# 32-row scores for one more head group, a third pair of score banks, last softmax sums inverted on ScalarE, and the last output in two column halves

### What is the reference?

```python
# end of the third block
attn = softmax(einsum('bhnd,bhmd->bhnm', q, k) * scale)
x = x + gate_msa * (out @ Wo)
xn = layer_norm(x) * (1 + scale_mlp) + shift_mlp
x = x + gate_mlp * (gelu(xn @ W1, approximate=False) @ W2)
# fourth block
h = _ln(x) * (s1 + 1.0) + sh1                                # norm 6
q = q * rsqrt(sum(q * q)) * sm;  k = k * rsqrt(sum(k * k))   # per head
attn = softmax(einsum('bhqd,bhkd->bhqk', q, k) + attn_bias)
x = x + (out @ proj_w.T + proj_b) * g1
h = _ln(x) * (s2 + 1.0) + sh2                                # norm 7
x = x + (gelu(h @ fc1_w.T + fc1_b, approximate=True) @ fc2_w.T + fc2_b) * g2
```

### Which lines change?

Group 1 of the second attention reads 32 rows of queries and keys, as group 0 did. For score pairs 32 to 47 three pairs of banks take turns. The first attention's last sums go through one wide product and Ln and Exp on ScalarE, in place of a narrow product, a reciprocal, a copy and a spreading product. The order between the attentions differs: the value products of batch 0 come after the MLP's first products, norm 5 of batch 1 comes between the two clamps, the squares of queries and keys are issued singly, and both first operands are rounded on VectorE. Four short filler products on zeros stand among the first scores. At the end, batch 1's last products, update and output go in two halves of 256 columns.

```diff
+        def score_set(m):
+            if m < 32:
+                return m % 2
+            return (m - 32) % 3 if m < 48 else (m + 1) % 2
         def score_pair(m):
-            return ps[:, (slice(4, 6), slice(2, 4))[m % 2], :]
+            first = (4, 2, 0)[score_set(m)]
+            return ps[:, first:first + 2, :]
...
+            x_ready(sp, NUP, 0)
+            sp.dma_start(out[:, 0, :], state[NUP % 2][:, 0, :]).then_inc(s_out, 16)
+            for c in range(2):
+                sp.wait_ge(s_x, 2 * NUP + c)
+                sp.dma_start(out[:, 1, c * HT:(c + 1) * HT], state[NUP % 2][:, 1, c * HT:(c + 1) * HT]).then_inc(s_out, 16)
...
+            def last_columns(c):
+                _, nb, _, w2, _, _, k = MLPS[3]
+                cols = slice(c * HT, (c + 1) * HT)
+                for j in range(nb):
+                    pe.wait_ge(s_hid, mlp_base[3] + nb + j + 1)
+                    last = mm(ps[:, (branch_bank(k, 1), 0)[c], cols], w(w2, j * P), hid[:, j, 1, cols], start=(j == 0), stop=(j == nb - 1))
+                last.then_inc(s_m2, 1)
...
-                        if e % 2 == 0 and m >= 2:
-                            pe.wait_ge(s["b_exp"], 2 * m - 2)
-                        rows = slice(SP * j, SP * (j + 1)) if i == 0 else slice(0, P)
-                        keys = keys_of(0, j) if i == 0 else kg[i % RING][:, j, :]
+                        users = [n for n in range(m) if score_set(n) == score_set(m)]
+                        if e % 2 == 0 and users:
+                            pe.wait_ge(s["b_exp"], 2 * users[-1] + 2)
+                        if e == 68:
+                            pe.wait_ge(att[1]["qf"], 4)
+                            pe.wait_ge(att[1]["v_ready"], TT * B)
+                        rows = slice(0, P) if i >= 2 else slice(SP * j, SP * (j + 1))
+                        keys = kg[i % RING][:, j, :] if i >= 2 else keys_of(i, j)
...
                     def between_attentions():
                         second = mlp_second(2)
+                        mlp_first(2, 0, 2)
+                        pe.wait_ge(s["b_exp"], NE)
+                        mlp_first(2, 0, 3)
                         for j in range(4):
                             last = second(0, j)
                         last.then_inc(s_m2, 1)
-                        turn_sums(NR - 1)
+                        spread_sums(NR - 1)
                         center(6, 0)
-                        spread(NR - 1)
                         variance(6, 0)
-                        project(1, 1).then_inc(att[a]["proj"], 1)
+                        project(1, 1).then_inc(att[0]["proj"], 1)
                         center(5, 1)
-                        queries_and_keys(0)
+                        query_or_key(0, 0)
                         variance(5, 1)
+                        query_or_key(0, 1)
                         for t in range(2):
                             block_sum(0, t)
+                        mlp_first(2, 1, 0)
+                        mlp_first(2, 1, 1)
+                        first_operand(1, 0)
+                        mlp_first(2, 1, 2)
+                        first_operand(1, 1)
+                        mlp_first(2, 1, 3)
                         l3_values(0)
-                        mlp_first(2, 1, 0)
-                        for t in range(2):
-                            first_operand(1, t)
-                        for j in range(1, 4):
-                            mlp_first(2, 1, j)
...
+                            if e in (3, 5, 7, 9):
+                                keep_warm(1, 7)
...
-                        for j in range(4):
-                            last = second(1, j)
-                        last.then_inc(s_m2, 1)
+                        for c in range(2):
+                            last_columns(c)
...
-                    for t in range(2):
-                        clamp(0, t)
+                    clamp(0, 0)
                     norm(5, 1)
+                    clamp(0, 1)
...
+                    def invert_last():
+                        act.wait_ge(att[0]["o_spread"], NR)
+                        A(junk[0][:], ps[:, spread_bank(0, NR - 1), :], ACT.Ln).then_inc(att[0]["o_log"], 1)
+                        act.wait_ge(att[0]["o_log"], NR - 1)
+                        act.wait_ge(att[0]["o_norm"], NR - 1)
+                        A(junk[1][:], junk[0][:], ACT.Exp, scale=-1.0).then_inc(att[0]["o_rec"], 1)
...
-                    hidden(2, 1, 0)
-                    first_operand(1)
-                    for j in range(1, 4):
+                    for j in range(4):
                         hidden(2, 1, j)
```

More of the change, by code:

```diff
@@ L57 @@
 NUP = 7
+HT = T // 2
 NO_BIAS = (3, 4)
@@ L204, in build @@
                 "stage0", "stage1", "stage2", "b_raw", "b_exp", "pv", "o_copied", "o_spread",
-                "o_norm") + (("o_sum", "o_inv", "o_wide") if a != 1 else ()) + (("bias_exp", "dv_biased") if a == 2 else
+                "o_norm") + (("bias_exp", "dv_biased", "o_sum", "o_inv", "o_wide") if a == 2 else
                              ("o_log", "o_rec", "mrow_in0", "mrow_in1", "a_score", "a_max", "nm_hi", "nm_lo", "m_turned", "m_row"))})
@@ L211, in build @@
                     "qkv", "rot", "hi", "lo", "split_w0", "split_w1", "selected", "selected_hi", "first", "v_mm", "v_ready",
-                    "proj", "qf") + (("b1_out", "b1_rot") if a == 0 else ("qsum", "t1", "t2", "nrm", "ln", "q_hi"))}
+                    "proj", "qf") + (("b1_out", "b1_rot") if a == 0 else ("qsum", "t1", "t2", "nrm", "ln", "first_hi"))}
         BOUNDED = 2
@@ L262, in spread_bank @@
             if v == 0 and r >= NR - 2:
-                return (2 * BANKS, 0)[r - NR + 2]
+                return (2 * BANKS, 1)[r - NR + 2]
             return slot_bank(v, "spread", r) if r < NR - 1 else 2 * BANKS
         def branch_bank(k, b):
-            return {(3, 0): 3, (3, 1): 3, (4, 0): 2, (4, 1): 0, (5, 0): 0, (5, 1): 3, (6, 0): 2, (6, 1): 3}.get((k, b), b)
+            return {(3, 0): 3, (3, 1): 3, (4, 0): 2, (4, 1): 0, (5, 0): 0, (5, 1): 5, (6, 0): 4, (6, 1): 5}.get((k, b), b)
         def center_bank(n, b):
@@ L280, in first_bank @@
             if m == 3:
-                return (0, 1, 4, 5)[c % 4]
+                return c % 4
             return (6, 4, 5, 0, 1, 7, 0, 1)[c] if m == 2 else 4 + c % 4
@@ L409, in _ @@
                     by_bound(sp, groups)
[L410 to L413, removed]
+            x_ready(sp, NUP, 0)
[3 more added lines that the diff above has]
+                sp.dma_start(out[:, 1, c * HT:(c + 1) * HT], state[NUP % 2][:, 1, c * HT:(c + 1) * HT]).then_inc(s_out, 16)
+            sp.wait_ge(s_out, 48)
         @block.tensor
@@ L505, in first_operand, with query_or_key @@
                    start=True, stop=True).then_inc(att[a]["selected"], 1)
[L507 to L511, removed]
+            def query_or_key(b, t):
+                if t == 0:
+                    pe.wait_ge(s_ln, nth(6, b))
+                mm(ps[:, ((4, 5), (0, 1))[b][t], :], w(("l3_q", "l3_k")[t]), xm[:, b, :],
+                   start=True, stop=True).then_inc(att[1]["qkv"], 1)
             def l3_values(b):
@@ L626, in values @@
                         if kt == 0:
-                            pe.wait_ge(att[a]["v_ready"], TT if v == BOUNDED and i < GB else TT * B)
+                            pe.wait_ge(att[a]["v_ready"], i + 1 if v == BOUNDED and i < GB else TT * B)
                             if v == BOUNDED and i == 2:
@@ L647, in spread @@
                     def spread(r):
-                        pe.wait_ge(s["o_wide"], 1 if v == 0 else r + 1)
-                        wide = lnv[:, 1, :] if v == 0 else junk[r % 2][:]
+                        pe.wait_ge(s["o_wide"], r + 1)
                         for qt in range(TT):
-                            last = mm(ps[:, spread_bank(v, r), qt * P:(qt + 1) * P], wide[:, qt * P:(qt + 1) * P], ident,
+                            last = mm(ps[:, spread_bank(v, r), qt * P:(qt + 1) * P], junk[r % 2][:, qt * P:(qt + 1) * P], ident,
                                       start=True, stop=True)
@@ L660, in spread_sums @@
                             take_slot("spread", r)
-                        else:
+                        elif v == 1 or r == NR - 2:
                             pe.wait_ge(s["a_max"], NE // 2)
@@ L677, in batch0_under_waves @@
                             project(0, 0)
+                        if h == first + 2:
                             project(0, 1).then_inc(att[a]["proj"], 1)
-                        if h == first + 2:
-                            pe.wait_ge(s["a_max"], NE // 2)
-                            keep_warm(1, variance_bank(5, 0))
                         if h == first + 3:
@@ L691, in batch0_under_waves @@
                             keep_warm(1, first_bank(2, 0))
-                        if h in (first + 9, first + 11, first + 13):
+                        if h in (first + 9, first + 11):
                             mlp_first(2, 0, (h - first - 9) // 2)
```

(81 more changed lines are left out.)

4 lines of the change are left out of this document (1 added, 3 removed).

### Where does the old version spend its time?

How to read it: one execution, slowest core, us unless ns; L and a number is a source line. 1 busy time by engine, 2 the same in 40 slices (tenths; PEclk the granted TensorE clock), 3 DMA queues, 4 the chain that set the end, 5 groups by cost and what they waited for, 6 DMA issues and landing times.

```text
span 332.9 us, 4068 instructions
## 1 busy us (share of the span) xinstructions
PE 294.2 (88%) x1439; PEld 119.2 (36%) x1443; DVE 227.9 (68%) x251; ACT 232.1 (70%) x352; POOL 58.1 (17%) x44
## 2 busy tenths in 40 slices
PE   8789999899877786787799998999999899999993
PEld 3556434344222222222232244333344234343531
DVE  2792386578989888879742024489999989978210
ACT  4458678434388788888867856979997778777560
POOL 9500330037600000000000010442364000100010
PEclk9999799989999999999999999979999999999998
DMA  7940810044222201210000000532023520000001
GB/s 234 429 181 0 313 67 0 0 144 126 95 98 65 65 6 62 67 43 23 4 3 2 0 0 0 146 123 65 0 97 129 154 65 0 0 2 0 0 32 39
DMA packets 10472, 23.97 MB, mean 72 GB/s; under 512 B 1680, under 2 KB 1808, under 8 KB 9936
## 3 DMA queue, kind: packets, MB, share of 16 engines
q1 hardware_dynamic: 10448, 23.66, 20.9%
HBM read 17.50 MB, written 8.13 MB: 77 GB/s over the span
## 4 chain that ended last, share of the span: by engine, by line
PE 67%; DVE 12%; ACT 10%; issue 5%; POOL 2%; DMA 1%; SPq 0%; ACTq 0%; DVEq 0%
PE ps L635 13%; PE ps L587 9%; PE ps L616 7%; PE ps L456 6%; ACT prob L1536 5%; PE ps L464 5%; PE ps L433 5%; PE ps L438 4%; DVE prob L1142 3%; PE ps L423 3%; PE ps L669 2%; DVE mx L1060 2%; ACT prob L1507 1%; ACT mrow L1464 1%; PE ps L881 1%
## 5 line engine op out<-in xcount | busy, mean ns | idle before, releaser
L1536 ACT ACTIVATE prob<-ps 128x512 f32<-128x512 f32 x128 | 70.0, 595 | 23.0 <-PE ps L587 20.6
L1060 DVE TENSOR_REDUCE mx<-ps 128x2 f32<-128x1024 f32 x64 | 76.8, 1222 | 12.0 <-PE ps L572 11.9
L1142 DVE TENSOR_TENSOR prob<-prob,bias_k_exp 128x2048 f32<-128x2048 f32 x32 | 74.4, 2353 | 9.4 <-ACT prob L1507 9.3
L1507 ACT ACTIVATE prob<-ps 128x1024 f32<-128x1024 f32 x64 | 63.3, 1025 | 16.2 <-PE ps L616 12.7
L635 PE MATMUL ps<-prob,vx 128*32 128x512 f32 x512 | 68.2, 604 | 0.3 <-DVE prob L1142 0.2
L587 PE MATMUL ps<-qg,kg 32*128 32x512 f32 x112 | 27.9, 488 | 17.0 <-ACT prob L1536 15.7
L616 PE MATMUL ps<-qg,kg 128*128 128x512 f32 x112 | 39.4, 451 | 2.9 <-DMA kg<-split_k 1.5
L587 PEld LDWEIGHTS ps<-qg,kg 32*128 32x128 f32 x112 | 11.1, 181 | 50.1 <-ACT prob L1536 37.5
L1642 POOL TENSOR_SCALAR state_b<-state,gate_b 128x512 f32<-128x512 f32 x8 | 12.9, 1615 | 91.0 <-DVE state L975 90.9
L616 PEld LDWEIGHTS ps<-qg,kg 128*128 128x128 f32 x112 | 17.9, 188 | 30.1 <-ACT prob L1507 17.9
L572 PE MATMUL ps<-kg,qg 32*128 32x512 f32 x112 | 28.0, 495 | 0.3
(11 more groups left out here) (201 smaller groups left out, 367.1 us busy)
## 6 DMA issues: line engine op xcount, KB each, us to landing
qg<-split_q SPq DMA_DIRECT2D x14, 256.0 KB, 2.7
kg<-split_k SPq DMA_DIRECT2D x56, 64.0 KB, 2.4
weights<-weights_in SPq DMA_DIRECT2D x1, 2116.0 KB, 14.3
weights<-weights_in SPq DMA_DIRECT2D x1, 1536.0 KB, 9.7
bias_k<-bias_by_key SPq DMA_DIRECT2D x1, 1024.0 KB, 17.8
weights<-bias_by_query SPq DMA_DIRECT2D x1, 1024.0 KB, 4.8
split_q<-rows_q SPq DMA_DIRECT2D x2, 512.0 KB, 7.4
split_k<-rows_k SPq DMA_DIRECT2D x2, 512.0 KB, 8.5
```

What stands on the lines that cost most here:

```text
L1060: V.tensor_reduce(dst, ps[:, max_bank(p):max_bank(p) + 2, :], AX.X, ALU.max).then_inc(s["a_max"], 1)
L1142: V.tensor_tensor(four, four, bk_exp[:, kt, :].unsqueeze(1).to_broadcast([P, HG, T]), ALU.mult).then_inc(s["dv_biased"], 1)
L1507: A(prob[:, 2 * n % NPROB:2 * n % NPROB + 2, :], score_pair(n), ACT.Exp).then_inc(s["b_exp"], 2)
L1536: A(prob_of(e), ps[:, score_bank(v, e), :], ACT.Exp).then_inc(s["b_exp"], 1)
```

### What were the times without the change?

| | |
|---|---|
| time, median of 3 runs | 335.5 us (333.5 to 335.73) |
| the profiled execution: its time, its span | 334.75 us, 332.9 us |
| mean granted TensorE clock | 0.982 of full speed |
| busy over the span: TensorE, ScalarE, VectorE | 88%, 70%, 68% |
| VectorE busy from 220 to 300 us, by tens | 9.47, 9.18, 10.00, 10.00, 9.35, 8.94, 9.00, 8.31 us |
| TensorE busy from 220 to 300 us, by tens | 9.88, 10.00, 9.46, 8.48, 9.46, 10.00, 10.00, 9.69 us |
| granted clock from 200 to 240 us, by tens | 1.00, 0.92, 0.91, 1.00 |
| bias multiply of four heads on VectorE (L1142) | 32 times, 2353 ns mean |
| exponential of a score pair (L1507) | 64 times, 1025 ns mean |

### What happened to the run time?

Faster: a run takes 1.2% less time than it did.

The changed kernel took 329.68 us (median of 4 runs, 329.28 to 330.6), against 334.9 us of the kernel before beside it: a ratio of 0.9879, with a 95% interval of 0.984 to 0.9917. It is faster by 5.2 us or 1.2%. The profiled executions have spans of 328.8 and 332.9 us, 4.1 us apart.

What follows compares the result with a forecast made beforehand. Between the attentions a chain of short steps up to the first exponential bounds the time; behind it VectorE and TensorE are over 8 us busy in every 10. Gains 1.9 + 0.9 + 0.4 + 0.6 = 3.8 us give 331.7 us, range 329.0 to 335.3.

Steps and rivals of the forecast that it cites:

- the likeliest case: Whole kernel: faster by over 1%, chance 0.53, against 0.40 for within 1% and 0.07 for slower by over 1%.
- The start of the second attention: Between the attentions: norm 5 earlier, value products moved, new path of last sums; first exponential about 1.9 us earlier.
- The clock behind the start: MLP's second product at 217.46 us: earlier exponentials and fillers end the clock's fall; of about 1.0 us, perhaps 0.9 gained.
- 32-row scores: Second attention's scores: reading 32 rows acts where VectorE is full, so it brings nothing.
- The third pair of banks: Removes one 0.93 us wait on an exponential at 268.30 us; with VectorE nearly full behind it, 0.4 us counted.
- The end: Last products stay 3.6 us; half the update follows them, 0.35 us, and perhaps 0.25 us in the transfer: 0.6 us.
- The way to a slower end: Between the attentions: idle TensorE lowers the clock, added Ln and Exp delay norm 6's square; 338 us, slower chance 0.07.

### Why the forecast of 331.7 us held, and which of its terms were mis-sized

The forecast was a gain of 3.8 us, and the kernel went from 334.9 to 329.68 us: the way and the likeliest case (faster by over 1%) were right, the time within the range, and the sum too small. The gain has four parts, by stretches of the two profiled executions (4.83 us together): the new order between the attentions, with the new path of the last sums, brings 1.75 us (0.71 us up to the first exponential and 1.04 us behind it), the third pair of score banks 1.27 us, a load of code that no longer falls into the last transfer 1.31 us, and the half update 0.27 us. A further 0.26 us, in the transfers of keys in between, is scatter: in eight kernels with parts of the change put back or moved, that stretch took 12.3 to 12.7 us, before 12.41 us and with all of the change 12.15 us. That the sum came within 1.4 us is in part luck: the start was put 1.2 us too high, the banks and the end together 1.9 us too low, and most of what the end brought had a cause that the forecast did not name.

**The start of the second attention: 1.9 us forecast, 0.71 us measured; this step failed.** It put the first exponential of the second attention earlier by three terms: 0.8 us for norm 5 of batch 1 with one clamp ahead of it in place of two, 1.05 us for the value products, which it counted as a delay in front of the MLP's first products, and 0.1 us for the new path of the last sums. The value products were no delay: in the kernel before, TensorE still idled 0.55 us for VectorE behind them, so they had only filled a wait, and moving them frees nothing. The other two terms came out: counted from the last score product of the first attention, the last operation of norm 5 of batch 1 began 1.11 us earlier (20.24 us before, 19.13 us after), 0.24 us of it ahead of the update behind the last projection, where the new path of the sums ends, and 0.87 us behind that update. From norm 5 on lead the same six products, the last gelu, a table load of 1.28 us and the first exponential; that took 9.03 us in place of 8.63 us, and gave 0.40 us back. From the first of these six products to TensorE's next work pass 6.03 us in place of 5.74 us, 0.29 us of the 0.40 us. The new order puts the 32-row products between those of 128 rows: where the kind changes, the next product starts 1.05 us after the one ahead, while two of 128 rows in a row take 1.91 us, 0.96 us each. That the change of kind costs the difference is read from these rows; no run tried it alone.

**The clock behind the start: 0.9 us forecast, 1.04 us measured; right in size, wrong about the fillers.** In the kernel before, TensorE idled 0.77 and 0.42 us around the second scores of the second attention, and the granted clock was 0.50 of full speed, 1.2 GHz, from 219 to 221 us; four instructions took 2.85 us in place of 1.98 us. With the new order and no fillers the exponentials stood 0.70 us earlier, counted from the first attention's last score, the one idle there was 0.36 us, the clock stayed at 1.00, and the way from the first bias multiply of the second attention to the first clamp of batch 1, both on VectorE, took 16.41 us, as with all of the change (16.45 us) and against 17.42 us before. With only the fillers taken away it took 16.34 us. So the order keeps the clock up, and the fillers bring nothing that shows. That the shorter idle time is what kept it up is argued from the rows; no run changed the idle time alone.

**32-row scores: nothing forecast, and nothing that time can show.** With group 1 back in 128 rows the way from the first bias multiply to the first clamp of batch 1 took 0.35 us more, and the kernel 330.5 us, which the intervals do not tell from 329.68 us. With no fillers and 128 rows that way took 16.41 us, with fillers and 32 rows 16.45 us, so the rows only pay for the fillers.

**The third pair of banks: 0.4 us forecast, 1.27 us measured; the term was mis-sized.** The forecast took the one wait of 0.93 us that the chain names and halved it, because VectorE was nearly full behind it (8.94 to 9.35 us busy in each 10 us from 260 to 290 us). But from the first score on the keys of group 4, which come late, to the last wait for an exponential at 287 us the chain runs through TensorE, in order, from score to value product and on. The waits that ended were more than the named one: two rows of four scores shrank from 1.35 and 1.36 us to 1.12 us, since a wait of 0.23 or 0.24 us had no row of its own there, and the four scores around the named wait took 1.92 us before and 1.12 us after. The three make 0.80, 0.23 and 0.24 us, the whole of the 1.27 us. With nothing but the two pairs of banks put back, the stretch between these two marks took 29.94 us again, as before (29.96 us), against 28.69 us, and the kernel 331.25 us.

**The end: 0.35 us for the update and 0.25 us for the transfer forecast; 0.27 and 1.31 us measured. The transfer's term was mis-sized, and its reason was wrong.** It is not the size: with the products and the update in halves but the output of batch 1 sent in one piece, the end of the update to the end of the span took 2.87 us, as with two transfers (2.94 us). In the kernel before, a load of 16 KB of code ran from 329.56 to 331.12 us, into the last transfer, and nine of the transfer's 144 packets came one after another from 331.10 us on, 0.7 us behind the last of the others; the span ended 4.25 us after the update. Nine packets are what one of 16 DMA engines has to carry of 144. In all five kernels with 3.61 to 4.72 us at the end the transfer's last nine packets stand so, and the first of them starts within 0.03 us of the end of such a load; in the five with 2.66 to 2.94 us the load came behind the last packet. The packets' records do not name the DMA engine, so that the nine stood behind the load on the same one is worked out from these times. What puts the load there is not cleared up. Without the four fillers it fell into the halved transfer too (4.14 us), and with four very short products at another place in their stead it came behind the transfer again (2.66 us); but with the tail in one piece and eight very short products ahead, with which TensorE had as many products as with the halved tail, it still fell into the transfer (3.61 us). So small edits of TensorE's stream move the load, the length of the stream alone does not set its place, and that the change moved it out of the way is chance. The times of the runs do not show this part: 330.14 us without the fillers and 329.77 us with the four products elsewhere, 331.72 us and 331.9 us for the tail in one piece without and with the eight. The Trainium skill, "Advanced Engine Details and Errata", section "Sequencer and Instruction Queues" (ISA Cache), gives 16 KB or 256 instructions as the unit in which code is held, and the trace before agrees, with 13 packets of 0.21 MB in all on that queue and 2821 records of TensorE, its waits included, over eleven loads, 256 for each. By the Trainium skill, "DMA: Bandwidth & Descriptors", section "Queues, rings and completion order", a DMA engine drains a whole packet of one queue before it turns to another; the trace before agrees as far as it goes, with the nine late packets behind the one packet of the load, which took 1.6 us.

**The way to a slower end did not come.** It was a fall of the clock between the attentions, and a later square of norm 6 behind the added Ln and Exp. From 180 to 320 us of the trace after the granted clock is 1.00, and the square of norm 6 began 0.10 us later, counted from the same score (10.05 us before, 10.15 us after).

### What carries over to other kernels?

A product that moves out from in front of a step is worth only what the step really waited for it: if the row behind it shows idle time that another engine ended, the product was free. Where TensorE works in order and the chain runs through it, an extra pair of score banks pays for the waits that the chain names and for those folded into its groups of rows, even beside an engine that is about 90% busy. Before a gain at the very end is put down to a smaller transfer, look whether a load of code fell into it: four products more or fewer, far ahead, moved the end by 1.5 us in one pair of traces here.

### What did the runs show of the hardware that I had not expected?

The time from the last update to the end of the span was 2.66 to 2.94 us in five kernels and 3.61 to 4.72 us in five others; in all of the latter a 16 KB load of code fell within the last transfer, in none of the former, and the size of that transfer, 128 or 256 KB, did not tell them apart. And the clock of TensorE fell where work was dense on both sides of a short wait: in the run without fillers it was 0.50 from 260 to 262 us, after TensorE had been busy 0.19 and 0.23 us of the two us before 259 us, though other kernels with a wait of 1.5 us at the same place kept 1.00.
